# A gated cross-attention and ternary feed-forward layer: two transposes moved, two fillers out, the residual laid out anew

### What is the reference?

```python
def attention(h, memory, mask):
    scores = einsum('bsd,bmd->bsm', h, memory) / sqrt(512)
    attn = softmax(where(mask[:, None, :], scores, -1e30), axis=-1)
    return where(any(mask, -1)[:, None, None], einsum('bsm,bmd->bsd', attn, memory), 0)

def ternary_quant(w):
    s = mean(abs(w))
    return clip(round(w / s), -1.0, 1.0) * s

x = x + tanh(g_xattn[0]) * attention(layernorm(x), ctx_2048, mask)
h = layernorm(x)
g = silu(h @ ternary_quant(w1).T) * (h @ ternary_quant(w3).T)     # hidden size 1365
x = x + tanh(g_ffn[0]) * (g @ ternary_quant(w2).T)
```

### What does the change do?

The transposes in blocks of batches 2 and 3 leave their places in VectorE's list and stand behind the first sum beside chunk 4 (the fifth) of w1. The two fillers ahead of `total` 0 are gone. `x1_blocks` and `resT` are laid out so that the tokens of all batches lie side by side for each group of 128 features; the transpose now writes, and reads, in blocks of 32 columns apart from each other, the last sum is one flat operation for each piece, and the last group of features is cut at 272 of the 400 tokens where it was cut at 300.

```diff
--- before.py
+++ after.py
@@ -35,15 +35,15 @@
     ("mask", 0), ("x1T", 0), ("fill", 14), ("scores_lo", 0), ("mask", 1), ("scores_hi", 0), ("x1T", 1), ("mask", 2),
     ("scores", 1), ("PT", 0), ("x1T", 2), ("readout", 0), ("PT", 1), ("scores", 2), ("x1T", 3), ("readout", 1), ("cTT", 0),
     ("cTT", 1), ("cTT", 2), ("mask", 3), ("x2T", 0), ("cTT", 3), ("PT", 2), ("scores", 3), ("readout", 2), ("PT", 3),
-    ("x2T", 1), ("last_readout", 0), ("last_readout", 1), ("last_readout", 2), ("x2T", 2), ("late_fill", 2), ("total", 0),
+    ("x2T", 1), ("last_readout", 0), ("last_readout", 1), ("last_readout", 2), ("x2T", 2), ("total", 0),
     ("late_fill", 7), ("up1_early", 0), ("up1_early", 1), ("x2T", 3), ("up1_early", 2),
 ]
 DVE_STEPS = [
     ("stats1", 0), ("center1", 0), ("stats1", 1), ("center1", 1), ("max", 0), ("stats1", 2), ("center1", 2), ("max", 1),
     ("stats1", 3), ("alpha", 0), ("res", 0), ("blocks", 0), ("center1", 3), ("stats2", 0), ("norm2", 0), ("max", 2),
     ("alpha", 1), ("res", 1), ("alpha", 2), ("stats2", 1), ("norm2", 1), ("blocks", 1), ("x2lo", 0), ("max", 3), ("sum", 1),
-    ("alpha", 3), ("res", 2), ("stats2", 2), ("blocks", 2), ("norm2", 2), ("x2lo", 1), ("res", 3), ("mean", 0), ("x2lo", 2),
-    ("clip", 0), ("clip", 1), ("half", 0), ("stats2", 3), ("clip", 2), ("norm2", 3), ("clip", 3), ("blocks", 3), ("x2lo", 3),
+    ("alpha", 3), ("res", 2), ("stats2", 2), ("norm2", 2), ("x2lo", 1), ("res", 3), ("mean", 0), ("x2lo", 2),
+    ("clip", 0), ("clip", 1), ("half", 0), ("stats2", 3), ("clip", 2), ("norm2", 3), ("clip", 3), ("x2lo", 3),
     ("clip", 4), ("sum", 7),
 ]
 ACT_STEPS = [
@@ -71,7 +71,7 @@
     1: [("round", 10)], 5: [("round", 11)], 7: [("round", 12), ("round", 13)], 10: [("round", 14)],
 }
 DVE_BESIDE_U1 = {
-    1: [("sum", 9)], 2: [("clip", 5)], 4: [("sum", 8), ("clip", 6), ("mean", 1)],
+    1: [("sum", 9)], 2: [("clip", 5)], 4: [("sum", 8), ("blocks", 2), ("blocks", 3), ("clip", 6), ("mean", 1)],
     6: [("sum", 18), ("clip", 7), ("sum", 17)], 8: [("sum", 13), ("clip", 8), ("sum", 15)], 10: [("clip", 9)],
 }
 DVE_BESIDE_U3 = {
@@ -104,7 +104,7 @@
     GROUPS += [(0, a * CW, min(b * CW, HCW)) for a, b in ((1, 2), (2, 4), (4, 6), (6, 9), (9, HC))]
     GROUPS += [(n, a * CW, min(b * CW, HC * CW if n == 2 else HCW)) for n in (1, 2) for a, b in ((0, 3), (3, 6), (6, 9), (9, HC))]
 
-    OUT_PIECES = [(d, 0, BC) for d in range(DC - 1)] + [(DC - 1, 0, BC - 1), (DC - 1, BC - 1, BC)]
+    OUT_PIECES = [(d, 0, NT) for d in range(DC - 1)] + [(DC - 1, 0, NT - P), (DC - 1, NT - P, NT)]
     NO = len(OUT_PIECES)
     QSLOT = 3
     QRING = 3
@@ -169,8 +169,8 @@
     probT = [sb(f"probT{i}", [P, MC, S]) for i in range(2)]
     x1_rows = sb("x1_rows", [P, BC * D])
     x1 = [x1_rows[0:S, k * D:(k + 1) * D] for k in range(BC)]
-    x1_blocks = sb("x1_blocks", [P, BC * D])
-    resT = sb("resT", [P, BC * DC, S])
+    x1_blocks = sb("x1_blocks", [P, P // BLOCK, BC * P])
+    resT = sb("resT", [P, DC, NT])
     x2hi = sb("x2hi", [P, DC, NT], FP16)
     x2lo = sb("x2lo", [P, DC, NT], FP16)
     th = [sb(f"th{i}", [P, NT]) for i in range(HRING)]
@@ -328,15 +328,16 @@
             for p in range(len(PIECES[2])):
                 load_w(2, p)
             sp.wait_ge(blocks_ready, BC)
+            placed = resT.rearrange("p c (k s) -> p (c k) s", s=S)
             for i in range(-(-S // BLOCK)):
                 for j in range(P // BLOCK):
                     n = min(BLOCK, S - i * BLOCK)
-                    own = x1_blocks[i * BLOCK:(i + 1) * BLOCK, :].rearrange("p (a r) -> p a r", r=P)
-                    sp.dma_start(resT[j * BLOCK:(j + 1) * BLOCK, :, i * BLOCK:i * BLOCK + n],
-                                 own[:, :, j * BLOCK:j * BLOCK + n]).then_inc(residual_moved, 16)
-            for i, (d, k, end) in enumerate(OUT_PIECES):
+                    own = x1_blocks[i * BLOCK:(i + 1) * BLOCK, j, :].rearrange("p (a q) -> p a q", q=BLOCK)
+                    sp.dma_start(placed[j * BLOCK:(j + 1) * BLOCK, :, i * BLOCK:i * BLOCK + n], own[:, :, 0:n])\
+                        .then_inc(residual_moved, 16)
+            for i, (d, first, end) in enumerate(OUT_PIECES):
                 sp.wait_ge(fin_ready, i + 1)
-                sp.dma_start(out_t[d * P:(d + 1) * P, k * S:end * S], fin[:, d, k * S:end * S]).then_inc(stored[i], 16)
+                sp.dma_start(out_t[d * P:(d + 1) * P, first:end], fin[:, d, first:end]).then_inc(stored[i], 16)
             for i in range(len(OUT_PIECES)):
                 sp.wait_ge(stored[i], 16)
 
@@ -555,7 +556,9 @@
                 elif name == "blocks":
 
                     dve.wait_ge(x1_ready, k + 1)
-                    dve.transpose(x1_blocks[:, k * D:(k + 1) * D], x1_rows[:, k * D:(k + 1) * D]).then_inc(blocks_ready, 1)
+                    dve.transpose(x1_blocks.rearrange("p j (c k q) -> p j c k q", c=DC, q=BLOCK)[:, :, :, k, :],
+                                  x1_rows[:, k * D:(k + 1) * D].rearrange("p (c j q) -> p j c q", c=DC, q=BLOCK))\
+                        .then_inc(blocks_ready, 1)
                 elif name == "stats2":
                     dve.wait_ge(x1_ready, k + 1)
                     stats(k, x1[k], bn2, mv2, stats2, 1.0)
@@ -596,12 +599,10 @@
                     step(name, i)
             dve.wait_ge(coef_ready, 2)
             dve.wait_ge(residual_moved, 16 * (P // BLOCK) * -(-S // BLOCK))
-            for i, (d, k, end) in enumerate(OUT_PIECES):
+            for i, (d, first, end) in enumerate(OUT_PIECES):
                 dve.wait_ge(y_ready, i + 1)
-                dve.scalar_tensor_tensor(fin[:, d, k * S:end * S].rearrange("p (b s) -> p b s", s=S),
-                                         Yb[i][:, 0:(end - k) * S].rearrange("p (b s) -> p b s", s=S), beta[:, :],
-                                         resT.rearrange("p (b c) s -> p b c s", c=DC)[:, k:end, d, :],
-                                         ALU.mult, ALU.add).then_inc(fin_ready, 1)
+                dve.scalar_tensor_tensor(fin[:, d, first:end], Yb[i][:, 0:end - first], beta[:, :],
+                                         resT[:, d, first:end], ALU.mult, ALU.add).then_inc(fin_ready, 1)
 
         @block.tensor
         def _(pe):
@@ -746,7 +747,7 @@
                     total(2)
 
             def down(i, c):
-                d, first, end = OUT_PIECES[i][0], OUT_PIECES[i][1] * S, OUT_PIECES[i][2] * S
+                d, first, end = OUT_PIECES[i]
                 for part in (ghi, glo):
                     at = c * CW + d * P
                     own = slice(0, rows_of(c))
```

### Where does the old version spend its time?

How to read it: one execution, slowest core, us unless ns; L and a number is a source line. 1 busy time by engine, 2 the same in 40 slices (tenths; PEclk the granted TensorE clock), 3 DMA queues, 4 the chain that set the end, 5 groups by cost and what they waited for, 6 DMA issues and landing times.

```text
span 88.2 us, 1402 instructions; the slowest of 8 cores (86.8 to 88.2 us)
## 1 busy us (share of the span) xinstructions
PE 81.6 (93%) x480; PEld 49.1 (56%) x480; DVE 55.5 (63%) x123; ACT 48.1 (55%) x85; POOL 22.6 (26%) x43
## 2 busy tenths in 40 slices
PE   5999989899999999977999999999999999999960
PEld 4667445545567444535755566555655666655650
DVE  0350465729676859987899659999599663504340
ACT  2302022611279189796499999994969599000000
POOL 5870087100215201102000000000889717500000
PEclk9999999999999999999999999999999999999999
DMA  2999999999999999999999927542000000002222
GB/s 30 237 266 275 299 309 305 338 306 336 326 344 318 292 351 326 327 294 339 346 353 309 187 30 108 88 44 7 0 7 0 0 0 0 0 7 93 93 93 93
DMA packets 13000, 16.48 MB, mean 187 GB/s; under 512 B 9217, under 2 KB 9986, under 8 KB 12482
## 3 DMA queue, kind: packets, MB, share of 16 engines
q1 hardware_dynamic: 12848, 16.40, 62.4%
q10 hardware_dynamic: 146, 0.00, 0.1%
HBM read 14.76 MB, written 0.82 MB: 177 GB/s over the span
## 4 chain that ended last, share of the span: by engine, by line
PE 70%; DMA 9%; DVE 9%; POOL 2%; issue 2%; ACT 2%; SPq 1%; DVEq 0%
PE Ub L730 27%; PE Ub L753 12%; DMA x_in<-x 9%; PE Ub L646 6%; PE Ub L660 6%; PE Rb L730 5%; PE Sb L753 4%; PE Rb L646 3%; PE Sb L660 3%; DVE bn L478 2%; PE Ub L622 2%; DVE x_rows L553 2%; PE Ub L698 1%; ACT q_ring L421 1%; POOL rs L360 1%
## 5 line engine op out<-in xcount | busy, mean ns | idle before, releaser
L730 PE MATMUL Ub<-x2hi,wq 128*128 128x400 f16 (+3 forms) x88 | 25.5, 310 | 1.4 <-DVE wq L524 1.2
L730 PE MATMUL Ub<-x2lo,wq 128*128 128x400 f16 (+3 forms) x88 | 25.6, 310 | 0.0
L393 POOL TENSOR_TENSOR w_region<-gf,w_region 128x400 f16<-128x400 f32 (+1 forms) x11 | 10.4, 972 | 25.1 <-ACT w_region L469 25.1
L730 PEld LDWEIGHTS Ub<-x2hi,wq 128*128 128x128 f16 (+1 forms) x88 | 8.8, 101 | 6.7 <-DVE x2lo L568 1.3
L753 PE MATMUL Ub<-w_region,w_raw 128*128 128x400 f16 (+5 forms) x88 | 12.2, 290 | 0.0
L730 PEld LDWEIGHTS Ub<-x2lo,wq 128*128 128x128 f16 (+1 forms) x88 | 8.7, 100 | 4.5
L753 PEld LDWEIGHTS Ub<-w_region,w_raw 128*128 128x128 f16 (+1 forms) x88 | 8.1, 98 | 4.7
L609 PE MATMUL Rb<-shares 128*128 128x256 f16 x39 | 7.2, 367 | 1.0 <-POOL shares L345 1.0
L478 DVE BATCH_NORM_STATS2 bn<-x_in 100x6 f32<-100x512 f32 x4 | 2.8, 689 | 8.0 <-DMA x_in<-x 8.0
L432 ACT ACTIVATE xT<-Ub 128x400 f32<-128x400 f32 x4 | 2.0, 500 | 10.0 <-PE Ub L622 10.0
L524 DVE TENSOR_SCALAR wq<-q_ring 128x1536 f16<-128x1536 int16 (+4 forms) x11 | 4.9, 449 | 3.4 <-ACT q_ring L421 3.1
(11 more groups left out here) (86 smaller groups left out, 130.3 us busy)
## 6 DMA issues: line engine op xcount, KB each, us to landing
ctx_n_region<-ctx_n SPq DMA_DIRECT2D x4, 768.0 KB, 16.1
ctx_t_region<-ctx_t SPq DMA_DIRECT2D x3, 722.0 KB, 9.8
w_region<-w SPq DMA_DIRECT2D x4, 512.0 KB, 21.2
w_raw<-w SPq DMA_DIRECT2D x2, 1024.0 KB, 20.9
ctx_t_region<-w SPq DMA_DIRECT2D x2, 1024.0 KB, 17.9
x_in<-x SPq DMA_DIRECT2D x4, 224.0 KB, 9.2
resT<-x_blocks SPq DMA_DIRECT2D x12, 64.0 KB, 2.3
out_t<-x_in SPq DMA_DIRECT2D x3, 200.0 KB, 2.1
```

The costliest lines, as they stand in the source:

```text
L393: pool.tensor_tensor(glo[own, c, :], gf[c % HRING][own, :], ghi[own, c, :], ALU.subtract).then_inc(glo_ready, 1)
L730: last = pe.matmul(Ub[pos % NU][0:cols, first:end], wq[n][:, at:at + cols], part[:, d, first:end], start=d == 0 and part is x2hi, stop=d = ...
```

### What were the times without the change?

| | |
|---|---|
| time, median of 3 runs | 90.21 us (89.97 to 91.61) |
| the profiled execution: its own time, and span of its slowest core | 90.24 us, 88.2 us |
| PE (TensorE matmuls) busy | 81.6 us, 93% |
| DVE (VectorE) busy | 55.5 us, 63% |
| ACT (ScalarE) busy | 48.1 us, 55% |
| POOL (GpSimd) busy | 22.6 us, 26% |

### What was expected?

TensorE was taken to bound the kernel, except at the start and from 33 to 43 us, where VectorE leads. Transposes and fillers gave 0.0 us; 90.21 - 0.05 = about 90.15 us, range 89.7 to 90.7.

### What happened to the run time?

The kernel now needs 0.9% less time.

| | before | changed |
|---|---|---|
| time, median (lowest to highest, runs) | 90.27 us (89.97 to 91.61, 4) | 89.31 us (89.29 to 89.50, 4) |
| ratio, 95% interval | | 0.991 (0.988 to 0.9939) |
| profiled execution: its time, span of the slowest core | 90.24 us, 88.2 us | 89.29 us, 87.3 us |

The kernel became 0.9% faster. The ratios, and the spans of cores in the table further down, leave out single runs that were over 1.5% slower than the fastest of their kernel, such as the 91.61 us.

The account below looks back on a forecast made before the run.

Parts of the forecast that it names:

- The transposes of batches 2 and 3: VectorE's list, old places: batch 2's lay inside a wait, batch 3's ahead of an idle 0.30 us; removing each gives 0.0 us.
- Their new place: Idle VectorE stretch of 1.75 us ahead of the clip at 51.63: moved transposes cost 1.4 us there, effect 0.0 us.
- the forecast way to a slower kernel: Moved transposes, with scattered block order, take twice as long: tenth chunk delayed 0.55 us, 90.8 us; three times, 92 us.
- The fillers: Without two, the product of sums comes some 0.2 us earlier, but the mean waits for VectorE's residual sum: 0.0 us.
- The end: Last pieces cut 272 and 128 wide: perhaps 0.05 us less for flat operands, last operation longer; -0.1 to +0.05 us.
- the last two pieces: VectorE's final output operations, 400 columns in all, cut 272 and 128 wide instead of 300 and 100; 0.86 us for both.

### Why was the prediction wrong?

**The main cause.** The change cut the last group of features at token 272 instead of 300, and with it the rows of the last two stores: the boundary in a row of 1,600 bytes moved from byte 1200 to byte 1088, a multiple of 64. With that cut alone put back the kernel took 90.15 us, against 90.25 for the kernel before beside it; with the two transposes and the two fillers alone put back it took 89.56 us. What counts is that the boundary lies at a multiple of 64 bytes (or of 32, see below), not the length of the rows: cut at byte 1152 the kernel took 89.47 us, cut at byte 1040, with longer rows, 90.05 us. The last store's confirmation, from its last packet to its landing, took 0.38 to 1.06 us on the eight cores before and 0.37 to 0.41 us after. A smaller part comes with the same cut on every core: behind VectorE's end the last store sends its first packet some 0.15 us sooner.

**The transposes of batches 2 and 3: right.** The prediction said that the block transpose of each batch lay inside a wait of VectorE and that taking it out gives nothing. After the change VectorE waits 0.68 us for GpSimd where the one was and 0.92 us instead of 0.30 for ScalarE where the other was, and the work behind them starts as far from the first load as before, within 0.02 us.

**Their new place: right.** It said that the two transposes cost 1.4 us beside the fifth chunk, in an idle stretch of VectorE of 1.75 us, with 0.35 us left. The two took 1.29 us and left 0.54 us. The scattered order of blocks cost nothing: at their old places the transposes took 0.70 to 0.71 us each with the new order as with the old. So the forecast way to a slower kernel, transposes that take twice as long, did not come about.

**The fillers: right.** It said that without the two idle matmuls the mean starts no sooner, as it waits for VectorE's residual sum and not for TensorE's product. After the change that sum still ends where the mean starts (36.06 + 0.74 = 36.80 us), 27.35 us behind the first load against 27.33.

**The end: the step that failed.** The prediction priced "the last two pieces" by VectorE's 0.86 us and gave the cut -0.1 to +0.05 us. For VectorE the range holds: its last work ended 0.04 us later, counted from the first load. The operations took 0.50 and 0.35 us, with a wait of 0.17 us for TensorE between them that the prediction did not have. But the end of the kernel is the landing of the last store, some 2 us behind VectorE, and the sum has no term for it. The page of the profile showed the stores at 2.1 us from issue to landing, and the diff showed that their rows change. From VectorE's end to the end of the span the profiled slowest core took 2.60 us before and 2.12 us after, 0.5 us less: 0.4 us of it is the confirmation, the rest the sooner first packet. The other 0.45 us by which the profiled spans differ is the arrival of the first load, no part of the change. As a median over runs, the slowest of eight cores is 0.55 to 0.8 us shorter with the cut at a multiple of 64 bytes (three kernels) than in the kernel before, against 0.05 us forecast and a range that ended 0.4 us above the measured 89.31.

**Why the metric moved by more than a typical core.** The late confirmations hit single cores: in the profile of the kernel before, three of eight took over 0.7 us, and the metric takes the slowest. With the cut at 300 put back, the median core was 0.15 us and the slowest core 0.55 us longer than in the kernel beside it that had only the transposes and fillers put back; against the changed kernel in its own session it was 0.25 and 0.8 us.

**Which part of a store, and which rows.** The Trainium skill, "DMA: Bandwidth & Descriptors", section "Anatomy of one DMA — SWDGE (gpsimd) path", puts most of the fixed time of a DMA, about 2 us in all, into the wait until the target memory has confirmed the last byte, longest for device memory; it tells this of DMAs that GpSimd issues. These stores are issued by SyncE, and the trace agrees only where the confirmation is latest. On core 2 of the changed kernel 0.85 us pass to the first packet, 0.35 us with sending and 0.38 us with the confirmation; on core 0 of the kernel cut at 260, the confirmation was 1.48 of 2.67 us.

The Trainium skill, "DMA: Bandwidth & Descriptors", section "Specifications", puts a read-modify-write on transfers under 512 bytes. Here the length did not decide: with rows of 448 bytes from byte 1152 the kernel took 89.47 us, with rows of 560 bytes from byte 1040 it took 90.05 us.

The Trainium skill, "Collectives: The Full Stack", section "Rules for kernel authors", wants buffers aligned to 32 bytes to avoid a read-modify-write; that is told of collectives. The run with a boundary at byte 1120, a multiple of 32 and not of 64, gave 89.66 us against 89.97 for the kernel before beside it, and a last store that was no later than the full rows of its own core. That leans to 32 bytes, but does not confirm it. No run here shows what the memory does with a partly covered stretch; that it is a read-modify-write is not shown.

**What stays open.** Whether the stretch is 32 or 64 bytes; whether the last store or also the one before it, whose rows end at the same boundary, brings the delay; which cores are hit, which differed between the profiles; and why on some cores full rows were late too, up to 0.57 us before the change and 0.63 us with the boundary at byte 1120. Each kernel's confirmations are from one profiled execution. The boundaries are counted from the start of a row; where the tensor itself starts in memory is not known.

### What carries over to other kernels?

Follow the chain to the landing of the last store and price that landing as a term of its own: a change that cuts the output otherwise changes it. When the last store goes out in part of a row, cut the row at a multiple of 64 bytes (the rows here are 1,600 bytes, themselves such a multiple), and compare the landings of all cores, since the metric takes the slowest and a median core hides most of it. A removed operation gains nothing if its place is a wait that something else ends; the idle time in the row behind it says so beforehand.

### What did the hardware show that was not expected?

- The confirmation of a small store to device memory depended on where its rows begin and end. With boundaries at bytes 1088 and 1152 of the row it took 0.37 to 0.47 us on every core of three profiles; at bytes 1200 and 1040 it took 0.38 to 1.48 us in three others, differing by core.
- Rows of 400 bytes in a tensor of their own, 512 bytes apart, were as late (0.36 to 1.28 us, kernel 90.33 us), so it does not take two stores that write the same stretch.
- When a store of 100 columns was issued 0.38 us behind the one before it, its first packet came 0.90 to 0.97 us behind its issue; for one of 128 columns, issued 0.52 us behind, it was 0.79 to 0.85 us.
- A block transpose on VectorE that reads and writes in runs of 32 columns took 0.70 to 0.71 us for 128x512, as with all 512 columns side by side, and two in a row took 1.29 us.
